# A layer norm's input read from PSUM, and four epsilons folded into the aggregation of the moments

**Profiler page.** How to read it: one execution, slowest core, us unless ns; L and a number is a source line. 1 busy time by engine, 2 the same in 40 slices (tenths; PEclk the granted TensorE clock), 3 DMA queues, 4 the chain that set the end, 5 groups by cost and what they waited for, 6 DMA issues and landing times.

```text
span 890.0 us, 17618 instructions
## 1 busy us (share of the span) xinstructions
PE 663.9 (75%) x4715; PEld 571.2 (64%) x4715; DVE 629.0 (71%) x2210; ACT 410.5 (46%) x982; POOL 554.4 (62%) x645
## 2 busy tenths in 40 slices
PE   2676988877887888788877733588999999999500
PEld 1454766765776666666755532488989989989500
DVE  4458788888888888888986446266777676776465
ACT  1343465545655565457554421244555554545300
POOL 3012336778777877777778877176777777777600
PEclk9989999999999999999999855699999999999855
DMA  3500001101111111110000102222232322222299
GB/s 86 174 18 18 2 18 42 36 27 36 44 36 32 30 45 37 41 42 27 23 15 25 33 30 71 69 79 76 80 83 83 83 80 82 83 78 82 70 366 318
DMA packets 75956, 60.09 MB, mean 68 GB/s; under 512 B 11605, under 2 KB 69490, under 8 KB 75922
## 3 DMA queue, kind: packets, MB, share of 16 engines
q1 hardware_dynamic: 52786, 33.40, 13.4%
q0 software_dynamic: 12416, 21.20, 7.5%
q10 hardware_dynamic: 10720, 5.11, 2.0%
HBM read 32.31 MB, written 27.28 MB: 67 GB/s over the span
## 4 chain that ended last, share of the span: by engine, by line
POOL 43%; issue 24%; DVE 15%; DMA 7%; PE 6%; ACT 1%; SPq 1%; POOLq 1%; ACTq 0%; DVEq 0%
POOL xrows L416 17%; POOL yrows L493 14%; DVE src L740 3%; DVE stats L723 3%; POOL turns L491 3%; DMA out<-srcT 2%; POOL rstd L404 2%; POOL hkeep L444 2%; POOL rstd_h L404 2%; DMA yrows<-n3x,hidT 2%; DMA hidT<-xrows 1%; DVE mv L728 1%; DVE hkeep L880 1%; DMA fc1T<-yrows 1%; PE psC L1286 1%
## 5 line engine op out<-in xcount | busy, mean ns | idle before, releaser
L416 POOL DMA_INDIRECT xrows<-n3x,slot_i x160 | 183.3, 1145 | 49.1 <-issue 49.1
L493 POOL DMA_INDIRECT yrows<-n3x,hidT x164 | 163.2, 995 | 37.8 <-issue 25.6
L1004 DVE COPY fc_now<-fc1T 128x512 f32 x164 | 64.2, 433 | 52.0 <-issue 51.8
L670 ACT ACTIVATE n3x<-attn,hidT 128x128 f32<-128x128 f32 x164 | 56.9, 394 | 90.3 <-DVE attn L987 90.3
L515 ACT ACTIVATE n<-r,shift,rstd 128x128 f32<-128x128 f32 x160 | 64.8, 481 | 58.4 <-DVE shift L735 58.4
L1275 PE MATMUL psA<-km,fc_now 128*128 128x128 f32 x656 | 88.1, 278 | 0.0
L1067 PE MATMUL psC<-x1T,w 128*128 128x320 f32 x256 | 87.5, 447 | 0.4
L1275 PE MATMUL psB<-km,fc_now 128*128 128x128 f32 x656 | 87.5, 277 | 0.0
L1076 PE MATMUL psC<-w,hidT 128*128 128x128 f32 x640 | 87.3, 297 | 0.0
L1286 PE MATMUL psC<-tail,srcT 128*128 128x128 f32 x656 | 86.8, 275 | 0.0
L1076 PEld LDWEIGHTS psC<-w,hidT 128*128 128x128 f32 x640 | 82.9, 211 | 4.2 <-issue 4.2
(11 more groups left out here) (206 smaller groups left out, 1393.3 us busy)
## 6 DMA issues: line engine op xcount, KB each, us to landing
hidT<-xrows SPq DMA_DIRECT2D x164, 65.0 KB, 1.9
xin<-in_x SPq DMA_DIRECT2D x16, 375.0 KB
hidT<-yrows SPq DMA_DIRECT2D x8, 640.0 KB, 7.8
fc1T<-yrows SPq DMA_DIRECT2D x8, 640.0 KB, 8.1
yrows<-n3x,hidT POOLq DMA_INDIRECT x164, 2.3
xrows<-n3x,slot_i POOLq DMA_INDIRECT x160, 2.5
out<-src ACTq DMA_DIRECT2D x8, 256.0 KB, 7.2
out<-srcT ACTq DMA_DIRECT2D x8, 256.0 KB, 7.5
```

What stands on the lines that cost most here:

```text
L416: pool.indirect_dma_start(xrows[:, :], bass.IndirectOffsetOnAxis(slot_i[0:n, par, k, t:t + 1], 0), n3x[0:n, par, k, t, :], None, compute_o ...
L493: pool.indirect_dma_start(yrows[:, :], bass.IndirectOffsetOnAxis(xj[:, r, v, D + 1:].bitcast(i32), 0), yj[:, r, v, :], None, compute_op=AL ...
L670: last = nc.scalar.activation(yj[:, r, v, :], y_b[:, 1 - q, v, :], ACT.Copy, scale=xj[:, r, v, D:D + 1])
L1004: last = nc.vector.tensor_copy(fc1_now[:, q, v, :], fc1T[:, bass.ds(e * (2 * HID), 2 * HID)])
```

**Timings so far.**

| | before |
|---|---|
| median of 3 runs | 893.14 us (891.53 to 893.62) |
| profiled execution: own time, span | 891.96 us, 890.0 us |
| TensorE busy | 663.9 us, 75% |
| VectorE busy | 629.0 us, 71% |
| ScalarE busy | 410.5 us, 46% |
| GpSimd busy | 554.4 us, 62% |
| VectorE src<-hkeep,mv_h,rstd_h, 80 tiles | 54.0 us, mean 739 ns |
| GpSimd veps<-mv,eps_tile, 48 | 15.4 us, mean 320 ns |
| VectorE mv<-stats, 250 to 420 us, 90 | 8.0 us, mean 155 ns |
| period of the pipeline between two batches (chain of waits, r of 251.00 and of 280.15 us) | 29.15 us |

**Task.**

```python
def _layernorm(x, axis=-1, eps=1e-05):
    m = jnp.mean(x, axis=axis, keepdims=True)
    v = jnp.var(x, axis=axis, keepdims=True)
    return (x - m) / jnp.sqrt(v + eps)
...
    def _L0_attn_ref(src, ...):
        ...
        attn = attn.transpose(0, 2, 1, 3).reshape(B, S, E) @ Wo + bo
        x = _ln(src + attn, g1, be1)
        ff = jax.nn.relu(x @ W1 + b1) @ W2 + b2
        return _ln(x + ff, g2, be2)
...
    h = _L0_tok_ref(x, L0_tok_W, L0_tok_b)
    h = h + _L0_attn_ref(_layernorm(h, axis=-1), ...)
    h = h + _L0_ffn_ref(_layernorm(h, axis=-1), ...)
    return h
```

**Change tried.** The five input tiles are normalised from psA, where the transposes left them, and no longer from the copy hkeep; the moments are still taken from hkeep. The GpSimd addition of epsilon is gone from all four norms. In its place each row of `stats` has nine numbers in place of six: bn_stats writes two triples (count, mean, count times variance), and a third triple, set once at the start, holds count 0, mean 0 and 128 times epsilon. bn_aggr reads all nine, so that the variance that it writes already contains epsilon.

```diff
-        eps_tile, neg_half = sb("eps_tile", 128, NT), sb("neg_half", 128, NT)
+        neg_half = sb("neg_half", 128, NT)
...
-        stats_h, mv_h, veps_h, rstd_h = sb("stats_h", 128, NT, 6), sb("mv_h", 128, NT, 2), sb("veps_h", 128, NT), sb("rstd_h", 128, NT)
+        stats_h, mv_h, rstd_h = sb("stats_h", 128, NT, 9), sb("mv_h", 128, NT, 2), sb("rstd_h", 128, NT)
...
-            nc.gpsimd.memset(eps_tile[:], LN_EPS).then_inc(s["consts_ready"], 1)
+            for n, stats in enumerate((stats_h, stats_1, stats_2, stats_3)):
+                nc.gpsimd.memset(stats[:], 0.0).then_inc(s["eps_ready"], 1)
+                pool.wait_ge(s["eps_ready"], n + 1)
+                nc.gpsimd.memset(stats[:, :, 8:9], D * LN_EPS).then_inc(s["consts_ready"], 1)
...
-            def inv_std(b, mv, veps, rstd, x, used):
+            def inv_std(b, mv, rstd, x, used):
 
                 need(pool, s[x + "_moments"], b + 1)
-                nc.gpsimd.tensor_tensor(veps[:], mv[:, :, 1], eps_tile[:], ALU.add).then_inc(s[x + "_veps"], 1)
-                need(pool, s[x + "_veps"], b + 1)
                 need(pool, used, b)
-                nc.gpsimd.tensor_tensor(rstd[:], veps[:], neg_half[:], ALU.pow).then_inc(s[x + "_rstd"], 1)
+                nc.gpsimd.tensor_tensor(rstd[:], mv[:, :, 1], neg_half[:], ALU.pow).then_inc(s[x + "_rstd"], 1)
...
                 for t in range(NT):
-                    last = nc.vector.bn_stats(stats[:, t, :], tiles[t])
+                    last = nc.vector.bn_stats(stats[:, t, 0:6], tiles[t])
...
-                    normalise(b, [tile(src[:, par, :], t) for t in range(NT)], kept(b), mv_h, rstd_h, s["h_rstd"], s["src_ready"])
+                    normalise(b, [tile(src[:, par, :], t) for t in range(NT)], pair(psA, 0, 1), mv_h, rstd_h, s["h_rstd"], s["src_ready"])
```

More of the change, by code:

```diff
@@ L89, in build @@
         r1 = sb("r1", 128, TP)
-        stats_1, mv_1, veps_1, rstd_1, shift_1 = sb("stats_1", 128, NT, 6), sb("mv_1", 128, NT, 2), sb("veps_1", 128, NT), sb("rstd_1", 128, NT), sb("shift_1", 128, NT)
+        stats_1, mv_1, rstd_1, shift_1 = sb("stats_1", 128, NT, 9), sb("mv_1", 128, NT, 2), sb("rstd_1", 128, NT), sb("shift_1", 128, NT)
         n1 = sb("n1", 128, TP)
@@ L96, in build @@
         r2 = sb("r2", 128, TP)
-        stats_2, mv_2, veps_2, rstd_2, shift_2 = sb("stats_2", 128, NT, 6), sb("mv_2", 128, NT, 2), sb("veps_2", 128, NT), sb("rstd_2", 128, NT), sb("shift_2", 128, NT)
+        stats_2, mv_2, rstd_2, shift_2 = sb("stats_2", 128, NT, 9), sb("mv_2", 128, NT, 2), sb("rstd_2", 128, NT), sb("shift_2", 128, NT)
         n2 = sb("n2", 128, TP)
-        stats_3, mv_3, veps_3, rstd_3 = sb("stats_3", 128, NT, 6), sb("mv_3", 128, NT, 2), sb("veps_3", 128, NT), sb("rstd_3", 128, NT)
+        stats_3, mv_3, rstd_3 = sb("stats_3", 128, NT, 9), sb("mv_3", 128, NT, 2), sb("rstd_3", 128, NT)
         n3x = sb("n3x", 128, 2, 2, NT, XROW)
@@ L169, in build @@
         psX = (psB[:, 2, :], psC[:, 2, :])
-        NAMES = """first_loaded biases_loaded weights_loaded consts_ready setup_pool setup_pe setup_act setup_dve x_loaded_even x_loaded_odd x_transposed xs_ready u_ready h_ready
-            h_transposed h_kept stats_h_done h_moments h_veps h_rstd src_ready src_transposed srcT_ready
+        NAMES = """first_loaded eps_ready biases_loaded weights_loaded consts_ready setup_pool setup_pe setup_act setup_dve x_loaded_even x_loaded_odd x_transposed xs_ready u_ready h_ready
+            h_transposed h_kept stats_h_done h_moments h_rstd src_ready src_transposed srcT_ready
             kv_done k_exp k_act v_ready km_ready q_done q_exp q_act qm_ready kvacc_done kv_masked num_done den_ready z_ready attn_ready
-            attn_transposed attnT_ready proj_done r1_ready stats_1_done r1_moments r1_veps r1_bias r1_rstd n1_ready n1_transposed
-            x1T_ready x1g_ready ffn1_done hid_ready ffn2_done r2_ready stats_2_done r2_moments r2_veps r2_bias r2_rstd
-            n2_ready n2g_ready hb_ready h2_ready stats_3_done h2_moments h2_veps h2_rstd n3_ready n3_copied n3_transposed xnT_ready
+            attn_transposed attnT_ready proj_done r1_ready stats_1_done r1_moments r1_bias r1_rstd n1_ready n1_transposed
+            x1T_ready x1g_ready ffn1_done hid_ready ffn2_done r2_ready stats_2_done r2_moments r2_bias r2_rstd
+            n2_ready n2g_ready hb_ready h2_ready stats_3_done h2_moments h2_rstd n3_ready n3_copied n3_transposed xnT_ready
             logits_done logits_ready top_ready top_at_ready chosen_ready taken_ready gap_ready odds_ready odds1_ready p1_ready p2_ready
@@ L216, in build @@
         SETUP = 19
-        CONSTS = 20
+        CONSTS = 23
         TOKB, BQ, B1, G1, BE1_COL = 0, 1, 2, 6, 7
@@ L387, in _ @@
             nc.gpsimd.memset(one8[:], 1.0).then_inc(s["consts_ready"], 1)
-            pool.wait_ge(s["consts_ready"], 19)
+            pool.wait_ge(s["consts_ready"], 22)
             nc.gpsimd.affine_select(out=before[:], in_=all_ones[:], compare_op=ALU.is_gt, fill=0.0, base=0,
@@ L450, in step @@
                 if live(b):
-                    inv_std(b, mv_2, veps_2, rstd_2, "r2", s["n2_ready"])
+                    inv_std(b, mv_2, rstd_2, "r2", s["n2_ready"])
                 b = i - 5
@@ L458, in step @@
                 if live(b):
-                    inv_std(b, mv_h, veps_h, rstd_h, "h", s["src_ready"])
+                    inv_std(b, mv_h, rstd_h, "h", s["src_ready"])
                 b = i - 2
@@ L477, in step @@
                 if live(b):
-                    inv_std(b, mv_1, veps_1, rstd_1, "r1", s["n1_ready"])
+                    inv_std(b, mv_1, rstd_1, "r1", s["n1_ready"])
                 b = i - 3
                 if live(b):
-                    inv_std(b, mv_3, veps_3, rstd_3, "h2", s["n3_ready"])
+                    inv_std(b, mv_3, rstd_3, "h2", s["n3_ready"])
             pipeline(pool, step)
```

**Outcome.** New time over old: 0.9626, so faster.

The changed kernel takes 859.73 us (857.33 to 862.23), against 893.38 us for the kernel before beside it: a ratio of 0.9626 (95% interval 0.9589 to 0.9663), 33.65 us less. 857 us was forecast. The profiled execution took 857.97 us, with a span of 856.0 us.

The account below looks back on a forecast made before the run. A loop of waits between GpSimd and VectorE, about 29 us a batch, was to bound the kernel. Tiles 33 us plus epsilon 9 us, less 2 and 1 us, gave 39 us; 3 us off: 857 us. No range, but an adverse case of 921 us.

Parts of the forecast that it names:

- a loop of waits between GpSimd and VectorE: Batch pipeline: this loop, with a period of about 29 us, sets the pace and no engine alone does.
- the overlap with the multiplications: Input tiles: GpSimd's two multiplications of 1.52 us each contend over SBUF, so five tiles take 3.75 us, not 1.37 us.
- The tiles, the term that was mis-sized: Five input tiles read from PSUM cost about as much as undisturbed ones: 2.4 us a batch, 14 batches, 33 us.
- The epsilon: GpSimd's epsilon additions: two of four lie in the loop, 0.27 us each with gap, 0.54 us times 16, 9 us.
- aggregation and memsets: Cost of the third triple: 0.1 us a batch in aggregations, 2 us, and 1 us for seven more memsets at the start.
- What is given back: TensorE's idle 1.82 us before the src transposes is under 2.4 us, GpSimd has little idle time: 3 us off.
- The way to the other side: Tiles wait for GpSimd even from PSUM, and aggregation takes twice its 155 ns: 921 us; no chance given.

**Why the prediction was right.**

**The main cause.** The kernel became 33.65 us faster above all because the five tiles of the input norm no longer wait for GpSimd. Read from SBUF, they took 3.75 us a batch, because two of them were held in turn, each until one of GpSimd's two multiplications of 1.52 us had ended; read from PSUM they take 1.69 us beside the same multiplications. With that read changed alone the kernel took 867.76 us against 894.87 us for the kernel before. With the epsilon folded into the aggregation alone it took 886.18 us. The two gains, 27.1 and 8.7 us, add up to 35.8 us, and the whole change brought 33.65 us with an interval of some 3 us to either side.

**What bounds the kernel.** The forecast named a loop of waits between GpSimd and VectorE with a period of about 29 us. That was right: the read saves 2.06 us in the tiles and 2.06 us in the period, and the epsilon 0.54 less 0.06 us and 0.48 us in the period. What is cut from this loop comes out of the time one to one, although in the steady part of the kernel before no engine was busy for more than 86% of the time. With both changes the period fell by 2.64 us, 0.10 us more than the 2.06 and 0.48 us of the two alone; where this 0.10 us comes from was not looked for.

**The contention.** The forecast took the overlap with the multiplications for the cause. That it was shows where the kernel after was run with only the first of the five tiles from SBUF: that tile took 1.49 us, the four PSUM tiles 1.36 us together beside the second multiplication, and the kernel took 873.25 us. "SBUF — State Buffer" in the Trainium skill, section "Who interferes with whom", states the rule: `tensor_scalar` can run in a two-port mode that uses the port pair shared with GpSimd, and who comes first has it for its whole instruction while the other blocks. By that rule each SBUF tile can be held for a full multiplication, and this trace agrees: 1.49 and 1.57 us beside 1.52 us. One run goes beyond the rule: in the kernel before with GpSimd's last sends moved ahead of its multiplications, one tile was held for 4.12 us, through the rest of a send and both multiplications and not for one instruction alone, and the kernel took 910.06 us.

**The tiles, the term that was mis-sized.** A tile from PSUM had been put at the price of an undisturbed one from SBUF, 1.37 us for five, a gain of 2.4 us in 14 batches, 33 us. It is dearer: 402 ns against 336 ns for one tile, 1.69 us for five. Also 13 batches showed the full 3.75 us, one had 2.51 us, and in the first two, where GpSimd multiplies nothing beside the tiles, PSUM costs 0.31 us more. So 13 x 2.06 + 0.82 - 2 x 0.31 = 27 us, 6 us less than forecast. The Trainium skill's "VectorE: DVE Perf Modes", section "Why PSUM operands drop a tier", says that a 32-bit PSUM operand leaves only the slowest mode, which is one element a cycle, while two a cycle are possible from SBUF; an estimate from this and from that page's clock of 0.96 GHz is 67 ns more for 128 elements, and the trace shows 66 ns.

**The epsilon.** Two of four additions were said to lie in the loop at 0.27 us each, 9 us, less 3 us for aggregation and memsets. The wait for rstd_h fell by 0.26 to 0.27 us, as forecast. The second norm's rstd is ready 1.25 us after GpSimd's send ahead of it ends, in place of 1.52 us, so that addition saved its 0.27 us too, although VectorE's wait there is 0.85 us in place of 0.70 us. The additions of the other two norms cost nothing in the steady part: with the epsilon folded in alone the period fell by 0.48 us and not by the 1.0 us of four additions. The aggregation of nine numbers takes 161 ns in place of 155 ns in the steady part, 0.02 us for five, 0.06 us a batch where 0.1 us was allowed. The memsets cost nothing that can be seen: the first input tile starts at 21.9 us, not later than before (22.3 us). At 0.48 us in 16 batches this part is worth 7.7 us where 6 us had been forecast; measured alone it brought 8.7 us with an interval of 5.4 to 11.5 us, and in its profile the last steady batch is 5.9 us early, so that 6 us is not refuted.

**What is given back.** The forecast took off 3 us in the loop, since TensorE idled for only 1.82 us before the src transposes. The wait did vanish, yet the loop gave back nothing. Some of the gain was lost elsewhere: of 35.2 us that the last steady batch was early, 33.35 us are left at the start of the experts (533.80 against 567.15 us). In the drain, in which the last batches leave the pipeline, TensorE ran more of its products at the lower of its two clock levels. The same 37 matmuls, in windows of the kernels before and after (columns: length, busy of TensorE, its weight loads, VectorE, ScalarE, GpSimd, granted clock, DMA share, GB/s):

```profile
489.49:500.34 10.85, 9.92 (x37) 6.57 (x37) 3.48 (x31) 6.88 (x14) 8.54 (x9) 0.76 0.16 48
```

```profile
454.03:467.93 13.90, 13.13 (x37) 8.95 (x37) 3.54 (x31) 6.83 (x15) 10.91 (x10) 0.54 0.14 43
```

And in the timelines of TensorE twelve of these matmuls, before and after:

```profile
495.55 4.17 PE L1067 MATMUL psC<-x1T,w 128*128 128x320 f32 x12
```

```profile
460.83 6.47 PE L1068 MATMUL psC<-x1T,w 128*128 128x320 f32 x12
```

The granted clock was 0.76 of 2.4 GHz on average before and 0.54 after, a mean over time at 1.2 and at 2.4 GHz. The stretch took 3.05 us longer, of which the twelve matmuls are 2.3 us; 0.9 us of it came back before the experts. TensorE had been waiting for 4.67 us before and 4.40 us after just ahead of this stretch, so the wait does not tell the two apart; what kept the clock down longer was not tried.

**The way to the other side**, tiles that wait for GpSimd even from PSUM and aggregations of twice the time, did not come: 1.69 us and 161 ns.

So the mechanism was right, but that the forecast gain, 39 us less 3 us or 36 us, came so near the measured 33.65 us is in part luck. The tile term was 6 us too large. Against it stood some 1.7 us that the epsilon was worth more than forecast, and an allowance of 3 us for a loss in the loop that did not come, while 1.2 us were lost behind the last steady batch (35.2 against 34.0 us), outside the loop.

**What to carry to other kernels.**

Where VectorE works on a tensor that also lies in PSUM, and GpSimd computes or sends at the same time, compare the duration of the same VectorE instruction with and without GpSimd beside it: here the PSUM read is 66 ns dearer a tile when alone and 2.06 us cheaper over five beside two of GpSimd's multiplications. Price a PSUM operand by a PSUM row, not by an SBUF row of the same shape. Small GpSimd instructions in a chain of waits count in full (0.27 us each, of which 0.2 us is the instruction), those ahead of a wait for another engine cost nothing here; follow the loop, not the busy share.

**What was not expected of the hardware.**

- A held VectorE instruction can stay held over several GpSimd instructions. With the last sends moved ahead of the multiplications, one tile that takes 0.34 us alone was held for 4.12 us, through the rest of a send and two multiplications, and the kernel took 910.06 us, 15.2 us more than before. In the kernel before, with a multiplication first, the waiting tile got in between the two. Why it does not get in behind a send is open.
- Which engine wins is not fixed: in one step of that kernel all five tiles passed in 1.37 us and GpSimd was idle for 0.94 us before its send, in place of 0.23 us.
- bn_aggr takes a third triple of count 0 for 6 ns more, and GpSimd's power then works straight from the variance in 1.21 us, as it did from the sum.
- Another collision with GpSimd is in both kernels and was left as it is. Just before and while GpSimd adds be2 to hkeep (1.55 us), one of three small VectorE instructions in a row (the difference of the two top logits, the marks of the two choices, their sum) is held in the steady steps: one or another of them for 2.1 to 2.3 us before, the sum for 2.1 us after. The sum alone takes 0.18 us. Here too the instruction is held through the rest of a send and the whole operation behind it.
